# A graph kernel's segment mean with more buffers and an earlier one-hot, and a counting pass that copies bank by bank

### What does this kernel compute?

```python
def _segment_sum(src, seg, n):
    return jax.ops.segment_sum(src, seg, n)
...
sums = jax.ops.segment_sum(edge_feats, idx_dst, num_segments=n_nodes)
counts = jax.ops.segment_sum(jnp.ones((edge_feats.shape[0],), dtype=edge_feats.dtype), idx_dst, num_segments=n_nodes)
mean_edge = sums / jnp.maximum(counts, 1.0)[:, None]
out = jnp.concatenate([node_feats, mean_edge, global_feats[batch]], axis=1)
h = jnp.einsum('ni,oi->no', out, W)
...
x = _layernorm(x + _L0_gnn_ref(x, edge_attr_128, L0_gnn_global_feats, L0_gnn_W, edge_index, batch0), axis=-1)
x = _layernorm(x + _L1_gnn_ref(x, src, dst, ...), axis=-1)
```

### Which lines change?

The counting pass counts finished banks rather than groups: its matmuls signal after each bank, and each bank is copied by an instruction of its own. The mean pass gets six feature and output buffers for four; the matmul, vector and scalar engines handle `turn`, `lines` and `age` two groups ahead and `back`, `keep` and `matrix` one group ahead of `sums`. The sync engine's program of the mean pass is the same but for the number of buffers; it stands in the second block of code.

```diff
--- before.py
+++ after.py
@@ -60,7 +60,7 @@
 
 def over_groups(eng, step, lag=0, U=2):
 
-    first, last = (10, (GROUPS - 4) // 2 * 2) if U == 2 else (12, (GROUPS - 4) // 4 * 4)
+    first, last = -(-10 // U) * U, (GROUPS - 4) // U * U
     for n in range(first):
         step(group(n, U))
     with eng.Fori(first // U, last // U) as h:
@@ -337,7 +337,7 @@
                 sp.dma_start(snaps[0, :, :], snapb[0][:, :, :].rearrange("p k f -> p (k f)")).then_inc(s_st[0], 16)
 
                 def step(g):
-                    sp.wait_ge(s_snap, g.n + 1)
+                    sp.wait_ge(s_snap, 2 * (g.n + 1))
                     sp.dma_start(snaps[g.n + 1, :, :], snapb[1 - g.u][:, :, :].rearrange("p k f -> p (k f)"))\
                       .then_inc(s_st[1 - g.u], 16)
                 over_groups(sp, step)
@@ -353,7 +353,7 @@
 
                 def step(g):
                     if from_group(g, 2):
-                        dve.wait_ge(s_mm, g.n - 1)
+                        dve.wait_ge(s_mm, 2 * (g.n - 1))
                     at = bass.ds(g.n * T, T)
                     dve.tensor_tensor(oh_hi[g.u][:, :, 0:HI], iotab[:, 0:HI].unsqueeze(1).to_broadcast([128, T, HI]),
                                       digits[:, at, 0:1].to_broadcast([128, T, HI]), ALU.is_equal).then_inc(s_hi, 1)
@@ -369,26 +369,27 @@
                     first = isinstance(g.n, int) and g.n == 0
                     pe.wait_ge(s_hi, g.n + 1)
                     pe.wait_ge(s_lo, g.n + 1)
-                    if from_group(g, 1):
-                        pe.wait_ge(s_snap, g.n)
                     for k in range(2):
+                        if from_group(g, 1):
+                            pe.wait_ge(s_snap, 2 * g.n - 1 + k)
                         for c in range(T):
                             last = pe.matmul(banks[:, k, 0:RADIX], oh_hi[g.u][:, c, 128 * k:128 * (k + 1)],
                                              oh_lo[g.u][:, c, :], start=first and c == 0, stop=c == T - 1,
                                              skip_group_check=True)
-                    last.then_inc(s_mm, 1)
+                        last.then_inc(s_mm, 1)
                 over_groups(pe, step)
 
             @block.scalar
             def _(act):
                 def step(g):
-                    act.wait_ge(s_mm, g.n + 1)
                     if from_group(g, 1):
                         if g.u == 1:
                             act.wait_ge(s_st[0], (g.h + 1) * 16)
                         else:
                             act.wait_ge(s_st[1], g.h * 16)
-                    act.activation(snapb[1 - g.u][:, :, :], banks[:, 0:2, 0:RADIX], ACT.Copy).then_inc(s_snap, 1)
+                    for k in range(2):
+                        act.wait_ge(s_mm, 2 * g.n + 1 + k)
+                        act.activation(snapb[1 - g.u][:, k, :], banks[:, k, 0:RADIX], ACT.Copy).then_inc(s_snap, 1)
                 over_groups(act, step)
 
 
@@ -650,7 +651,7 @@
         with ExitStack() as c2:
             sem, pair = semaphores(c2, "m_")
             own = scratch(c2, "m_")
-            U = 4
+            U = 6
             feat = [own(f"rows{u}", [128, T, WS]) for u in range(U)]
             mo = [own(f"mo{u}", [128, T, WM]) for u in range(U)]
             headc = own("headc", [GROUPS, T, 1])
@@ -730,11 +731,14 @@
                     sum_same(pe, g, feat[g.u], WM, sums_at(g), s_mm)
 
                 turn(group(0, U))
-
-                def step(g):
-                    back(g)
+                turn(group(1, U))
+                back(group(0, U))
+
+                def step(g):
+                    if near(g, 2):
+                        turn(near(g, 2))
                     if near(g, 1):
-                        turn(near(g, 1))
+                        back(near(g, 1))
                     sums(g)
                 over_groups(pe, step, U=U)
                 pe.wait_ge(s_ends, 32)
@@ -779,12 +783,14 @@
 
                 dve.wait_ge(s_first, 2)
                 age(group(0, U))
-
-                def step(g):
-                    if near(g, 0):
-                        matrix(g)
+                age(group(1, U))
+                matrix(group(0, U))
+
+                def step(g):
                     if near(g, 1):
-                        age(near(g, 1))
+                        matrix(near(g, 1))
+                    if near(g, 2):
+                        age(near(g, 2))
                     if near(g, -1):
                         share(near(g, -1))
                 over_groups(dve, step, 1, U=U)
@@ -818,12 +824,14 @@
                     last.then_inc(s_mean, 1)
 
                 lines(group(0, U))
-
-                def step(g):
+                lines(group(1, U))
+                keep(group(0, U))
+
+                def step(g):
+                    if near(g, 2):
+                        lines(near(g, 2))
                     if near(g, 1):
-                        lines(near(g, 1))
-                    if near(g, 0):
-                        keep(g)
+                        keep(near(g, 1))
                     if near(g, -1):
                         mean(near(g, -1))
                 over_groups(act, step, 1, U=U)
```

### What did one profiled run look like?

The page is one execution under the profiler, slowest core; times in us unless marked ns, Lnnn a source line. Parts: engine busy times, 40 slices in busy tenths (PEclk is TensorE's granted clock), DMA queues, the critical chain, the costliest instruction groups (busy, mean ns, idle before and its releaser), DMA issues. The chain is left out here.

```text
span 5869.6 us, 85771 instructions
## 1 busy us (share of the span) xinstructions
PE 4138.1 (70%) x18827; PEld 2875.0 (49%) x18827; DVE 3914.1 (67%) x12807; ACT 2270.7 (39%) x5395; POOL 3729.0 (64%) x3770
## 2 busy tenths in 40 slices
PE   5678876667775766666587777676677657777776
PEld 2356655554443555555444444455555544444443
DVE  6768863337886544444499999645444548888888
ACT  1245543337785111111155555311111116666666
POOL 0047760017776777777677777677777767777776
PEclk9999995558997888888799999888888878888887
DMA  3244435546664222222233333222222223333333
GB/s 87 94 125 151 152 124 121 122 109 141 148 150 106 78 79 78 78 78 77 70 94 94 97 94 93 70 77 78 79 78 77 78 69 102 102 102 102 102 98 88
DMA packets 532190, 578.28 MB, mean 99 GB/s; under 512 B 113571, under 2 KB 368908, under 8 KB 532112
## 3 DMA queue, kind: packets, MB, share of 16 engines
q1 hardware_dynamic: 388794, 289.87, 18.0%
q0 software_dynamic: 101120, 210.71, 15.7%
q10 hardware_dynamic: 42198, 76.82, 3.6%
HBM read 366.55 MB, written 210.55 MB: 98 GB/s over the span
## 5 line engine op out<-in xcount | busy, mean ns | idle before, releaser
L1491 POOL DMA_INDIRECT n_ag<-attn_rows,n_node_at x784 | 779.1, 994 | 406.7 <-issue 191.6
L624 POOL DMA_INDIRECT edge_rows<-s_rows,s_place x392 | 381.1, 972 | 472.6 <-issue 467.2
L1387 PE MATMUL banks<-ident,a_hs 128*128 128x128 f32 x784 | 167.6, 351 | 620.3 <-DMA a_hd<-h,a_ix 312.3
L635 DVE TENSOR_TENSOR same<-slant,ages 128x512 f32<-128x512 f32 x294 | 203.9, 693 | 445.5 <-ACT ages L806 262.2
L1273 POOL DMA_INDIRECT a_hs<-x,a_ix x392 | 381.7, 974 | 143.4 <-issue 111.2
L1065 POOL DMA_INDIRECT z_mg<-mean_rows,z_node_at x392 | 386.4, 986 | 133.6 <-issue 125.0
L1273 POOL DMA_INDIRECT a_hs<-h,a_ix x392 | 382.0, 974 | 125.8 <-issue 111.5
L1273 POOL DMA_INDIRECT a_hd<-x,a_ix x392 | 378.0, 964 | 129.7 <-issue 124.2
L1273 POOL DMA_INDIRECT a_hd<-h,a_ix x392 | 376.7, 961 | 129.5 <-issue 124.9
L1574 PE MATMUL banks<-n_h1T,w 128*128 128x512 f32 (+1 forms) x784 | 434.1, 682 | 5.7 <-ACT n_h1T L1621 5.5
L1387 PEld LDWEIGHTS banks<-ident,a_hs 128*128 128x128 f32 x784 | 107.8, 174 | 636.1 <-issue 319.7
(11 more groups left out here) (205 smaller groups left out, 11225.2 us busy)
## 6 DMA issues: line engine op xcount, KB each, us to landing
attn_rows<-a_ar SPq DMA_DIRECT2D x196, 272.0 KB
m_rows<-edge_rows SPq DMA_DIRECT2D x98, 262.0 KB
snap<-snapb SPq DMA_DIRECT2D x99, 256.0 KB
mean_rows<-m_mo SPq DMA_DIRECT2D x98, 258.0 KB, 3.5
s_past<-snap SPq DMA_DIRECT2D x98, 256.0 KB, 3.4
s_rows<-in_edge_attr SPq DMA_DIRECT2D x97, 256.0 KB
z_xr<-in_x SPq DMA_DIRECT2D x97, 256.0 KB, 3.2
x<-z_o ACTq DMA_DIRECT2D x97, 256.0 KB
```

The costliest lines, as they stand in the source:

```text
L624: pool.indirect_dma_start(edge_rows, bass.IndirectOffsetOnAxis(place[g.u][:, c:c + 1], 0), rows[g.u][:, c, :], None).then_inc(s_scat[g.u], 16)
L635: dve.tensor_tensor(same[g.u % 2][:, :, :], slant[:, :].unsqueeze(1).to_broadcast([128, T, 128]), age.unsqueeze(2).to_broadcast([128, T, 1 ...
L1387: last = pe.transpose(banks[:, bank, c * 128:(c + 1) * 128], h[g.u][:, c, :], ident[:, :])
L1491: pool.indirect_dma_start(ag[g.u][0:g.P, c, :], None, attn_rows, bass.IndirectOffsetOnAxis(at[g.u][0:g.P, c:c + 1], 0))\
```

### How fast was the old version?

| what | value |
| --- | --- |
| median of 3 runs | 5885.05 us |
| profiled execution, its own time | 5871.37 us |
| profiled execution, span | 5869.6 us |
| PE (matmul) busy | 4138.1 us, 70% |
| DVE (vector) busy | 3914.1 us, 67% |
| ACT (scalar) busy | 2270.7 us, 39% |
| POOL busy | 3729.0 us, 64% |
| counting pass, first to last snapshot copy | 27.5 to 307.7 us |
| mean pass, first to last copy of ages | 875.4 to 1292.0 us |
| granted clock of the matmul engine, 100 to 200 us / 900 to 1250 us | 1.00 / 0.50 |

### What did the forecast say?

The prediction took the vector engine's one-hots to bound the counting pass and serial loads, one a group, the mean pass. It summed 5885 + 404 - 55 = 6234 us, range 6150 to 6300.

### Faster or slower?

The edit cost 5.8% of the run time.

The changed kernel took 6226.44 us (median, 6212.12 to 6237.47) beside 5884.1 us of the kernel before: a ratio of 1.0584, 95% interval 1.0556 to 1.0611, so 342 us slower. The profiled execution took 6237.47 us, its span is 6235.7 us.

What follows compares the result with a forecast made beforehand.

Steps and rivals of the forecast that it cites:

- the counting pass gains some 55 us: Counting pass: a wait per bank lets one bank be copied while another is counted, 0.57 us off each of 98 groups.
- the mean pass loses some 404 us: Mean pass: one load a group, 8.45 us a group instead of 4.29 over 97 groups, 404 us more.
- its loads become serial: Mean pass: load s+3 can't be issued until load s+2 has landed and been turned, one load a group.
- the ring: Mean pass: loop from load through turn, mean and store to next load, 8.6 us before, put into one group by the change.
- That more buffers would not help: Mean pass: load s+3 still waits for mean s-1, however many buffers there are.
- 8.6 + 0.3 - 0.4: Mean pass, per group: 8.6 us loop, about 0.3 added by the backward matmul, perhaps 0.4 saved by sooner landing; taken as 8.45.
- the vector engine's one-hots become the bound: Counting pass: with the copy overlapped, the vector engine's two one-hots set the pace, some 2.2 us a group.
- The other side: Mean pass: store free of next load, matmul-bound at 3.3 us a group, kernel 5733 us; faster by over 0.2% given 0.05.

### Why was the prediction right?

The prediction was that the counting pass gains some 55 us, that the mean pass loses some 404 us because its loads become serial, and that the kernel takes 6234 us. It took 6226.44 us. The cause is as forecast; that the two numbers are only 8 us apart is in part luck, as the counting pass gained 13 us more than forecast and the mean pass lost 8 us more.

**The main cause, shown.** The loads of the mean pass became serial, and the pass went from 416.6 to 828.7 us. Count the groups of edges by s: a group is loaded, its destinations are turned into a row, and later its mean is formed and stored. The sync engine issues load s+3 only behind store s-1, and the change put mean s-1 behind the turned line of load s+2 on the scalar and vector engines. Each load thus waits for the one before it to land and be turned. The trace after has that ring with its times: load to turn 3.76 us, turn to mean 3.03, mean to store 1.31, store to next load 0.71, together 8.81 us for one group, where loads were 4.29 us apart before. Three edits each act on a link of the ring. Moving the store back by one group in the sync engine's list, and nothing else, brought the pass to 407.6 us, and by two groups to 304.3 us (the kernel to 5687.96 us, ratio 0.9695 to the kernel before). Leaving the stores and placing the mean ahead of the later groups' lines brought it to 450.7 us. So it takes both lists: either cut ends the loss.

**That more buffers would not help: right.** The kernel before with six buffers took 0.9998 of its time (0.9982 to 1.0013), and the new order with four buffers took 6237.5 us in its one run, as long as with six. Neither the loss nor its absence hangs on the buffers.

**The size of the ring: nearly right, by errors that partly cancel.** The prediction had 8.45 us a group over 97 groups. Its own terms, 8.6 + 0.3 - 0.4, give 8.5. It also called the mean in the ring that of the turned group; it is that of the group two before (three in the new order), which leaves the lengths as they are. The ring takes 8.8 us: the step from turn to mean grew by 0.38 us (2.65 to 3.03), as the backward matmul now stands in it, where the prediction took 0.3; the load came 0.3 us sooner where it took 0.4; and mean to next load, carried over as 1.9 us, took 2.0. But the serial part begins only at the fifth group: the first four loads are issued within 2.1 us at the start of the pass, and the fifth 12 us later. From the fifth load (819.4 us) to the last (1631.4 us) there are 93 steps of 8.73 us on the average. These 93 cost 26 us more than at 8.45 us, and the start of the pass some 20 us less than four such steps. The loss came out at 412 us for a predicted 404 us.

**The counting pass: right in kind, too small by 13 us.** The prediction said that the vector engine's one-hots become the bound, at 2.2 us a group, by adding their durations (0.97 and 1.22 us). The vector engine is busy 97% of 100 to 240 us in the changed kernel, so the bound is the one named. But in an undisturbed stretch a group's one-hots start every 2.02 us, as the records of two neighbours overlap by some 0.17 us in all, and the pass gained 67.9 us where 55 us were forecast. With this part of the change alone the kernel took 5794.67 us, 0.9874 of the time before (0.9854 to 0.9894). A sum of durations was an upper bound here; spacing of starts is what to use where a stretch with the engine full is in the trace. How it got there is less clear: the prediction put the whole gain down to the hidden copy, and the matmuls of this pass got faster as well, which it had not foreseen (eight took 1.05 us instead of 1.87). No run separates the two.

**The other side was real, but not reached.** The prediction gave 3.3 us a group and 5733 us for the case in which the store doesn't hold back the next load. With the stores two groups later the chip did 3.14 us a group and 5687.96 us, with the new order and the freed loads together. How much of it the later stores alone would give in the old order was not run, so the worth of the earlier turn and one-hot is not shown.

The Trainium skill says in "DMA: Bandwidth & Descriptors", in the section "Anatomy of one DMA — SWDGE (gpsimd) path", that DMA engines don't wait on semaphores: the wait is done on the issuing sequencer before dispatch. The section is on transfers that GpSimd issues, and here the sync engine issues them. This case's trace agrees: the sync engine stood at its store for 601 us of 700, and the load that is next in its list, with a free buffer, was not issued meanwhile.

### What carries over to other kernels?

Software pipelining moves a step to an earlier turn of every engine's list, and the list of the engine that issues the transfers has to move with it. For each load, write down the store (or wait) in front of it in the same list, what that store waits for, and whether this in turn needs an earlier load; the ring's length divided by the number of groups it spans is the pace, unless another limit is longer. Here the pace was 8.8 us over one group and 4.3 over two. Over three it would be 2.9, and another limit came first, at 3.1 us. Where a wait of a sync engine's queue is nearly the whole period, look at what stands behind it in the list before adding buffers.

### What was not expected of the hardware?

The matmuls of the counting pass changed their pace, though their shape did not change. Before, eight of them took 1.87 us from first start to last end; after, 1.05 us. The timelines of 150 to 156.5 us, before:

```profile
152.18 1.87 PE L376 MATMUL banks<-h_oh_lo,h_oh_hi 128*128 128x256 bf16 x8 [1.02 <-ACT snapb L391]
```

After:

```profile
153.38 1.05 PE L376 MATMUL banks<-h_oh_lo,h_oh_hi 128*128 128x256 bf16 x8 [1.12 <-DVE h_oh_lo L360]
```

The median record of one fell from 418 to 273 ns, and that of a weight load from 147 to 98 ns. The granted clock doesn't explain it as it is recorded: it reads 1.00, the 2.4 GHz level, all through 100 to 300 us before, and 0.88 on the average of 100 to 240 us in the faster pass after. The first 16 matmuls of this pass in the kernel after are slow too (418 ns, at a granted clock of 1.00, before a wait of some 12 us for the snapshot's store), and those behind them mostly fast. The counting pass changed alone has the fast pace as well (273 ns, clock 0.90), and so has every other run with the copy by bank, while six buffers alone left it at 418 ns. So it comes with the copy by bank and not with the mean pass.

The Trainium skill says in "TensorE: Matmul & The Clock Gate", in the section headed "Wait — 56ns, not 53.3ns?", that back-to-back matmuls start N / 1.2 GHz apart at the low clock and N / 2.4 GHz + 2.5 ns apart at the high one. By that, worked out as an estimate, 256 columns would be 213 and 109 ns apart. The bursts show (1.87 - 0.42) / 7 = 207 ns before and (1.05 - 0.27) / 7 = 111 ns after, which looks like the two levels; the recorded clock of the kernel before disagrees, and which of the two is right was not tried.

How the gain of the pass divides between the faster matmuls and the hidden copy is open, since either could be enough. At the slow pace with the copies hidden the matmuls need 1.87 us a group, less than the vector engine's 2.02. At the fast pace with the whole copy still in line, a group would take about 2.78 - 0.82 = 1.96 us, which is also less. Both are estimates from these durations; neither was run.
